# Fewer and larger image groups for the experts, and router logits taken from the first-norm rows

### Which function is being tuned?

```python
h = _L0_tok_ref(x, L0_tok_W_embed, L0_tok_b_embed, L0_tok_pos_embed)
h = jnp.concatenate([h, txt], axis=1)
h = h + _L0_attn_ref(_layernorm(h, axis=-1), L0_attn_Wq, ...)      # ends in: out @ W2
h = h + _L0_ffn_ref(_layernorm(h, axis=-1), L0_ffn_gate_w, L0_ffn_w1, L0_ffn_w2)
# _L0_ffn_ref, x is the normed h:
scores = jnp.einsum('ntd,ed->nte', x, gate_w)                      # 8 logits per token
probs = jax.nn.softmax(scores, axis=-1)
g, m = jax.lax.top_k(probs.transpose(0, 2, 1), k)                  # k = 81 tokens per expert and image
xin = x[batch_idx, m]
h = jnp.einsum('nekd,edf->nekf', xin, w1)                          # 256 -> 1024
h = jax.nn.gelu(h, approximate=False)
h = jnp.einsum('nekf,efd->nekd', h, w2)                            # 1024 -> 256
out = zeros.at[batch_idx, m].add(g[..., None] * h)
```

### What does the change do?

The group sizes go from 2, seven times 4, and 2 to 2, 4, four times 6, and 2. To make room, the gathered rows share memory with an image buffer, the weighted expert rows with the raw weights, and one of the three raw-weight buffers is dropped in favour of unused parts of the hidden buffer.

The router logits are no longer made from the second-norm rows. With a gate whose mean over the width is taken off, the logit is the product of that gate with h plus the attention's output, times the second norm's scale. The part of h comes from the turned f16 high and low first-norm rows (`route_near`, for the next image, in step 12), times the first norm's standard deviation; the attention's part comes from eight more columns in the output product, W2 times the gate. The turning of the second-norm rows, its copy, and the fp32 gate product go away. The middle token tile's output product is split in two halves that lie in two banks. `turn_output_weights` and `fold_gate` run once, at the first image.

```diff
-SIZES = (2, 4, 4, 4, 4, 4, 4, 4, 2)
+SIZES = (2, 4, 6, 6, 6, 6, 2)
...
-GAP = {1: 1, 2: 5, 3: 3, 4: 4, 5: 3, 6: 5, 7: 4, 8: 3, 9: 5, 10: 3, 11: 3, 12: 3}
-WARM = {1: 3, 2: 10, 3: 4, 4: 7, 6: 7, 7: 5, 8: 3, 10: 9, 11: 4, 12: 3}
+GAP = {1: 1, 2: 5, 3: 3, 4: 4, 5: 3, 6: 5, 7: 4, 8: 3, 9: 5, 10: 3, 11: 1, 12: 2}
+WARM = {1: 3, 2: 10, 3: 4, 4: 7, 6: 7, 7: 5, 8: 3, 10: 9, 12: 3}
 GAP_ROUTE = 6
 GAP_ROUND = 4
 GAP_REST = 8
+MIX = ((0, 2, 0, 0, D + NE), (1, 2, D + NE, 0, P), (1, 3, D + NE, P, D + NE), (2, 3, 0, 0, D + NE))
...
+        xg = xe[:, :, :].rearrange("p a w -> p (a w)").bitcast(F16)[:, 0:2 * G * 2 * D]\
+            .rearrange("p (e s d) -> p e s d", e=2, s=G)
...
-        raw3 = sb("raw3", [P, 3, WH])
+        raw2 = sb("raw2", [P, 2, WH])
+        y = raw2[:, :, :].rearrange("p a b -> p (a b)")[:, 0:2 * NC * D].rearrange("p (e c d) -> p e c d", e=2, c=NC)
 
 
 
         holes = h1[:, :, :, :, :].rearrange("p e k f n -> p e (k f n)").bitcast(F32)
-        raw = [raw3[:, k, :].rearrange("p (a b) -> p a b", a=2) for k in range(3)]
-        raw.append(holes[:, :, FO * SL // 2:FO * SL // 2 + WH // 2])
+        own = FO * SIZES[0] * CAP
+        raw = [raw2[:, k, :].rearrange("p (a b) -> p a b", a=2) for k in range(2)]
+        raw += [holes[:, k, own:own + WH].rearrange("p (a b) -> p a b", a=2) for k in range(2)]
...
+                def fold_gate():
+
+                    pe.wait_ge(c_w2T, 1)
+                    for hf in range(DH):
+                        for dh in range(DH):
+                            last = pe.matmul(pf[:, 0, NE * hf:NE * (hf + 1)], w2T[:, DH * hf + dh, :], gateT[:, dh, :],
+                                             start=dh == 0, stop=dh == DH - 1)
+                    last.then_inc(m_w2G, 1)
...
                 def mix(i):
                     pe.wait_ge(c_oT, i + 1)
-                    for c, (t0, n) in enumerate(CH):
-                        o, bank = (D * c, 2) if c < 2 else (0, 3)
+                    if i == 0:
+                        pe.wait_ge(c_w2G, 1)
+                    for c, bank, o, d0, d1 in MIX:
+                        t0 = CH[c][0]
                         for hf in range(DH):
-                            last = pe.matmul(pa[0:n, bank, o:o + D], oT[:, hf, t0:t0 + n], w2g[:, hf, :],
+                            last = pe.matmul(pa[:, bank, o:o + d1 - d0], oT[:, hf, t0:t0 + P], w2g[:, hf, d0:d1],
                                              start=hf == 0, stop=hf == DH - 1)
                     last.then_inc(M_W2, 1)
 
-                def route(i):
-                    pe.wait_ge(c_x2T, i + 1)
-                    for c in range(3):
-                        for hf in range(DH):
-                            last = pe.matmul(pa[:, 3, NE * c:NE * (c + 1)], x2T[:, hf, P * c:P * (c + 1)],
-                                             gateT[:, hf, :], start=hf == 0, stop=hf == DH - 1)
-                    last.then_inc(M_RTR, 1)
+                def route_near(i):
+
+                    pe.wait_ge(c_xT, i + 1)
+                    if i == 0:
+                        pe.wait_ge(c_gate, 4)
+                    else:
+                        pe.wait_ge(c_far, i)
+                    for c, (t0, _) in enumerate(CH):
+                        o = 2 * NE * c
+                        for k, (xp, m) in enumerate(((0, 2 * NE), (1, NE))):
+                            for hf in range(DH):
+                                last = pe.matmul(pa[:, 3, o:o + m], xT[:, xp, hf, t0:t0 + P],
+                                                 gate16[:, hf, :, :].rearrange("p k e -> p (k e)")[:, 0:m],
+                                                 start=k == 0 and hf == 0, stop=k == 1 and hf == DH - 1,
+                                                 skip_group_check=True)
+                    last.then_inc(M_NEAR, 1)
...
                         state(i)
+                        if i == 0:
+                            route_near(0)
                     elif p == 5:
                         pe.wait_ge(c_state, 2 * i + 1)
-                        if i:
-                            pe.wait_ge(c_lg, i)
+                        pe.wait_ge(c_near, i + 1)
                         scores(0, 0)
...
-                    elif p == 11:
-                        pe.wait_ge(c_xs, i + 1)
-                        turn(xs, pa, 2, True).then_inc(M_X2T, 1)
-                    elif p == 12:
-                        route(i)
+                    elif p == 12 and i + 1 < B:
+                        route_near(i + 1)
...
-                        act.wait_ge(M_X2T, i + 1)
-                        act.copy(x2T[:, :, :], pa[:, 2:4, 0:3 * P]).then_inc(c_x2T, 1)
...
+                    dve.wait_ge(c_gate, 1)
+                    dve.tensor_tensor(gateT[:, :, :], gateT[:, :, :],
+                                      pf[:, 1, DH * P:DH * P + NE].unsqueeze(1).broadcast_to([P, DH, NE]), ALU.subtract)\
+                        .then_inc(c_gate, 1)
...
-                    elif p == 12:
-                        dve.wait_ge(M_RTR, i + 1)
-                        dve.tensor_copy(lg[:, :, :, GROUP[i][1]], pa[:, 3, 0:3 * NE].rearrange("p (c e) -> p c e", c=3))\
-                            .then_inc(c_lg, 1)
+                    elif p == 12 and i + 1 < B:
+                        take_near(i + 1)
+
+                def take_near(i):
+
+                    dve.scalar_tensor_tensor(std[:, :], va[:, :], ung, rs[:, :], ALU.mult, ALU.mult).then_inc(c_std, 1)
+                    dve.wait_ge(M_NEAR, i + 1)
+                    dve.tensor_reduce(near[:, :, :], pa[:, 3, 0:6 * NE].rearrange("p (c k e) -> p c e k", c=3, k=2),
+                                      AX.X, ALU.add).then_inc(c_std, 1)
+                    dve.wait_ge(c_std, 2 * i + 2)
+                    dve.tensor_tensor(near[:, :, :], near[:, :, :], std[:, :].unsqueeze(2).broadcast_to([P, 3, NE]),
+                                      ALU.mult).then_inc(c_near, 1)
...
-                    dve.tensor_tensor(h2[0:HP, i % 2, 0:2, :],
-                                      pa[0:HP, 2, :].rearrange("p (c d) -> p c d", c=2),
-                                      h[0:HP, i % 2, 0:2, :], ALU.add)
+                    dve.tensor_tensor(h2[0:HP, i % 2, 0, :], pa[0:HP, 2, 0:D], h[0:HP, i % 2, 0, :], ALU.add)
+                    dve.tensor_tensor(h2[0:HP, i % 2, 1, :].rearrange("p (b d) -> p b d", b=2),
+                                      pa[0:HP, 2:4, D + NE:D + NE + P],
+                                      h[0:HP, i % 2, 1, :].rearrange("p (b d) -> p b d", b=2), ALU.add)
                     dve.tensor_tensor(h2[:, i % 2, 2, :], pa[:, 3, 0:D], h[:, i % 2, 2, :], ALU.add)\
                         .then_inc(c_h2, 1)
+                    dve.wait_ge(c_near, i + 1)
+                    dve.tensor_tensor(far[:, 1, :], pa[:, 3, D + NE + P:2 * D + 2 * NE - P], near[:, 1, :], ALU.add)
+                    dve.tensor_tensor(far[:, 0:3:2, :], pa[:, 2:4, D:D + NE], near[:, 0:3:2, :], ALU.add)\
+                        .then_inc(c_far, 1)
                     dve.wait_ge(c_h2, i + 1)
                     measure(h2[:, i % 2, :, :], st2, mv2, i + 1, c_st2, c_mv2)
 
                 def second_norm(i):
                     dve.wait_ge(c_mv2, i + 1)
                     inverse_root(mv2[:, :, 1], va2[:, :], rt[:, 0:3], rs2[:, :], 1.0, XS, 9 * i, c_rs2)
+                    dve.wait_ge(c_far, i + 1)
+                    dve.tensor_tensor(lg[:, :, :, GROUP[i][1]], far[:, :, :],
+                                      rs2[:, :].unsqueeze(2).broadcast_to([P, 3, NE]), ALU.mult).then_inc(c_lg, 1)
```

More of the change, by code:

```diff
@@ L375, in build @@
         wv = sb("wv", [P, DH, P])
-        w2g = sb("w2g", [P, DH, D])
-        undo = sb("undo", [P, 3])
+        w2g = sb("w2g", [P, DH, D + NE])
+        undo = sb("undo", [P, 4])
         small = sb("small", [NSMALL, P])
@@ L380, in build @@
         gateT = sb("gateT", [P, DH, NE])
-        unq, unw, unth = (undo[:, k:k + 1] for k in range(3))
+        gate16 = sb("gate16", [P, DH, 2, NE], F16)
+        mean_of = sb("mean_of", [P, P])
+        unq, unw, ung, unth = (undo[:, k:k + 1] for k in range(4))
         wsc = sb("wsc", [P, NE, 3])
@@ L419, in build @@
         xs = sb("xs", [P, 3, D])
+        std = sb("std", [P, 3])
+        near = sb("near", [P, 3, NE])
+        far = sb("far", [P, 3, NE])
         lg = sb("lg", [P, 3, NE, G])
@@ L471, in build @@
             .rearrange("p (k h n) -> p k h n", k=NR, h=DH)
-        wT = sc[:, 0, 0:2 * DH, :]
-        aam, aamr, apw, apinv, ascale = (sb("attn_" + n, [P, 2]) for n in ("am", "amr", "pw", "pinv", "scale"))
+        wT, w2T = sc[:, 0, 0:2 * DH, :], sc[:, 1, 0:2 * DH, :]
+        aam, aamr, apw, apinv, ascale = (sb("attn_" + n, [P, 3]) for n in ("am", "amr", "pw", "pinv", "scale"))
         am = sb("am", [P, 2, 4])
@@ L507, in build @@
         n_weights = 16 * (3 + 3 * HPH)
-        names = ("embed", "xT", "q", "gated", "state", "scoresA", "scoresB", "ret", "rows", "rowsT", "w2", "x2T",
-                 "router")
```

(74 more changed lines are left out.)

30 lines of the change are left out of this document (15 added, 15 removed).

### What does the profiler show before the change?

The page is one execution under the profiler, slowest core; times in us unless marked ns, Lnnn a source line. Parts: engine busy times, 40 slices in busy tenths (PEclk is TensorE's granted clock), DMA queues, the critical chain, the costliest instruction groups (busy, mean ns, idle before and its releaser), DMA issues. The chain is left out here.

```text
span 1938.6 us, 38484 instructions
## 1 busy us (share of the span) xinstructions
PE 1709.4 (88%) x15238; PEld 1319.7 (68%) x15238; DVE 1330.1 (69%) x3307; ACT 803.9 (41%) x1518; POOL 764.7 (39%) x598
## 2 busy tenths in 40 slices
PE   4877777679999999999999999999999999899886
PEld 2554666567776777777767777777776777566675
DVE  3677888977687667876687667867787557754432
ACT  0221434333443344444444444344443445355554
POOL 0101313134441654236433644256423543465454
PEclk9998988879999999999999999999999999899998
DMA  9966687759775887778775887688877875456575
GB/s 130 200 145 105 113 194 171 158 107 197 157 162 132 185 174 151 159 159 162 170 154 117 167 173 163 142 157 182 173 141 151 153 166 154 105 164 170 158 234 134
DMA packets 215470, 304.65 MB, mean 157 GB/s; under 512 B 60642, under 2 KB 189882, under 8 KB 196858
## 3 DMA queue, kind: packets, MB, share of 16 engines
q1 hardware_dynamic: 139186, 123.86, 38.3%
q10 hardware_dynamic: 20552, 135.65, 20.6%
q0 software_dynamic: 55552, 42.68, 14.0%
HBM read 242.52 MB, written 59.41 MB: 156 GB/s over the span
## 5 line engine op out<-in xcount | busy, mean ns | idle before, releaser
L865 PE MATMUL pf<-xin,wr 128*128 128x324 f16 (+1 forms) x3456 | 496.2, 289 | 48.1 <-ACT h1f L1006 43.4
L1501 POOL DMA_INDIRECT out_dram<-y,slout x200 | 349.0, 1745 | 477.5 <-ACT y L1034 343.6
L887 PE MATMUL pf<-h,wr 128*128 128x324 f16 (+1 forms) x3456 | 463.7, 289 | 0.0
L1006 ACT ACTIVATE h1f<-pf,wsc 128x324 f32<-128x324 f32 (+1 forms) x576 | 280.1, 498 | 416.9 <-PE pf L865 383.7
L865 PEld LDWEIGHTS pf<-xin,wr 128*128 128x128 f16 x3456 | 315.3, 99 | 176.1 <-ACT h1f L1006 47.9
L1346 DVE SCALAR_TENSOR_TENSOR h<-h1f,wsc,h 128x648 f16<-128x648 f32 (+1 forms) x288 | 259.4, 904 | 199.9 <-ACT h L1014 195.8
L887 PEld LDWEIGHTS pf<-h,wr 128*128 128x128 f16 x3456 | 314.9, 99 | 108.9 <-issue 3.3
L1486 POOL DMA_INDIRECT xg<-x_split,idx x256 | 280.1, 1094 | 249.9 <-DVE idx L1318 146.9
L658 PE MATMUL pa<-we,xt 128*98 128x256 f32 x768 | 175.9, 386 | 0.0
L1014 ACT ACTIVATE h<-h1f,wsc 128x648 f16<-128x648 f32 (+1 forms) x216 | 167.4, 775 | 7.0
L658 PEld LDWEIGHTS pa<-we,xt 128*98 128x98 f32 x768 | 166.1, 245 | 2.4
(11 more groups left out here) (148 smaller groups left out, 2325.6 us busy)
## 6 DMA issues: line engine op xcount, KB each, us to landing
wr<-w_split ACTq DMA_DIRECT2D x128, 1024.0 KB, 6.9
xt<-in_x_dram SPq DMA_DIRECT2D x160, 196.0 KB, 6.5
xt<-in_x_dram SPq DMA_DIRECT2D x96, 189.0 KB, 11.6
w_split<-wr SPq DMA_DIRECT2D x16, 1024.0 KB, 5.3
raw<-in_L_ffn_w_dram SPq DMA_DIRECT2D x24, 512.0 KB, 7.8
xe<-in_x_dram SPq DMA_DIRECT2D x32, 196.0 KB, 9.1
out_dram<-h SPq DMA_DIRECT2D x32, 196.0 KB
x_split<-xhl SPq DMA_DIRECT2D x32, 196.0 KB
```

Of the source, the lines that this page charges most:

```text
L865: last = pe.matmul(pf[:, m % 2, 0:n], wr[:, e % 2, 0, wp, o:o + P], xin[:, e % 2, hf, xp, 0:n], start=k == 0, stop=k == 5)
L887: last = pe.matmul(pf[:, 2 + dh, 0:n], wr[:, e % 2, 1, wp, o:o + P], hidden(e)[:, hp, f, :], start=k == 0, stop=k == 3 * FO - 1)
L1006: act.activation(h1f[:, m // 2 % 2, m % 2, 0:n], pf[:, m % 2, 0:n], ACT.Gelu, scale=wsc[:, e % NE, 0:1])\
L1501: pool.indirect_dma_start(out=out_rows, out_offset=bass.IndirectOffsetOnAxis(ap=slout[0:n, g % 2, e % NE, c:c + 1], axis=0), in_=y[0:n, e ...
```

### How long did it take before?

| what | value |
| --- | --- |
| median of 3 runs | 1936.94 us (1932.8 to 1940.5) |
| profiled execution | 1940.43 us, its span 1938.6 us |
| TensorE matmul busy | 1709.4 us, 88% of the span |
| VectorE busy | 1330.1 us, 69% |
| ScalarE busy | 803.9 us, 41% |
| GpSimd busy | 764.7 us, 39% |
| mean granted TensorE clock | 0.966 |

### What was expected?

TensorE was taken to bound the kernel where the change acts. Larger groups 36 us, fewer transposes some 3 and router net 66 sum to 105 us saved; some 15 taken back gives 1848 us, range 1812 to 1888.

### What happened to the run time?

The kernel now needs 0.59% less time.

| | before | after |
| --- | --- | --- |
| median | 1939.33 us (1932.8 to 1941.12, 6 runs) | 1928.52 us (1924.13 to 1931.39, 6 runs) |
| profiled execution's span | 1938.6 us | 1927.5 us |
| TensorE busy in the span | 1709.4 us | 1663.9 us |
| TensorE idle in the span | 229.2 us | 263.6 us |
| busy time inside half-clock stretches | 101.2 us | 153.5 us |

The ratio after to before is 0.9941, 95% interval 0.9921 to 0.996: faster by 11 us, where 91 had been forecast. The idle time is the span less the busy time, and the busy time inside half-clock stretches is added up from the trace. Its clock records are at 1.0 or 0.5 of 2.4 GHz.

What follows compares the result with a forecast made beforehand.

Steps and rivals of the forecast that it cites:

- The direction: Time of the whole kernel: faster by over 0.5% at 0.92, within 0.5% at 0.04, slower at 0.04.
- What a matmul costs: Expert products on TensorE: 158 and 93 ns for 324 and 162 columns, about 218 at 486; larger groups save 36 us.
- The router's work: Router on TensorE: xs transposes and fp32 gate product leave (93 us), smaller replacements come in; net 66 us saved.
- waits that go with the old matmuls: TensorE idle at the xs transposes (5.9 us) and the fp32 gate product (10.0 us), counted as saved.
- The small f16 matmuls: New router on TensorE: 384 matmuls replacing the old router's, about 54 ns each, 21 us.
- the enlarged output product: Output product on TensorE: halving one tile and eight more columns add about 6 us.
- What is taken back: Some 15 us off the saving: four-image experts fill six images of attention, attention chain not shorter, more small VectorE operations.
- five small operations: VectorE: about five more small operations per image, though two rounds of routing fewer; part of the 15 us taken back.
- The rival of the forecast: Attention's own chain paces at about 53 us per image; end near 1975 us; slower by over 0.5% given 0.04.
- The 50 us more of expert work behind the last image: End of the kernel, in the rival case: the last six-image group leaves 50 us more expert work.

### Why was the prediction wrong?

**The main cause.** The change does shorten TensorE's own work, by 71.7 us at full clock (1658.8 to 1587.1). 34.4 us came back as idle time and 26.2 us as matmuls run at half clock. Two things did this. The new router puts its near part (the part of the logits that comes from h) at the end of a chain on VectorE for which the scores must wait: with that part moved ahead of the state product, and nothing else but an ordering wait at two images, the changed kernel took 1898.35 us, 30 us less than the 1928.52 us of the change as made. The larger groups cost more than they save: alone on the kernel before they took 1949.17 us against 1936.42; on top of the new router, which with the old sizes took 1916.06, the loss is 6 to 12 us and not clear of the spread.

**The direction held.** A faster kernel was forecast with a chance of 0.92, and it is faster; the time lies far above the range of 1812 to 1888 us.

**What a matmul costs, the step that failed first.** The forecast divided the busy time of a group by its count, got 158 and 93 ns for 324 and 162 columns, and carried the straight line on to 218 ns at 486. Such a line has a fixed part per matmul, 23 ns in the mean of the two products, which 1536 fewer matmuls would save: 36 us. The fixed part is not there, and busy time divided by the count is not what one matmul occupies. In an unbroken run at full clock a matmul starts every 70, 137 and 205 ns for 162, 324 and 486 columns, which is 0.417 ns per column and 2 to 3 ns more. So 1536 fewer matmuls are worth about 4 us by that. The rest of the quotient was the depth of the pipeline at each run's ends, which is counted in two groups when another matmul follows at once, and stretches at half clock: a run of twelve 324-column matmuls is busy for 1.81 us, 151 ns each, and one of six for 0.99 us, 165 each. The Trainium skill, in "TensorE: Matmul & The Clock Gate", section "Wait — 56ns, not 53.3ns?", gives N divided by 2.4 GHz plus about 2.5 ns for back-to-back matmuls; the trace agrees, with 137 ns against 137.5 by that rule and 205 against 205. Measured, the sizes take 9 us (new router) to 17 us (old router) of work off TensorE, and the two expert products together only fell from 959.9 to 944.5 us of busy time, partly because more of them ran at half clock.

**The router's work, better than forecast.** Of the 66 us net that were forecast, 15.9 were waits that go with the old matmuls and 50 were work. The kernel with the new router alone has 62.9 us less TensorE work than before; some 3 us of that (an estimate, at 0.417 ns per column) are 12 of 201 clock-keeping matmuls of 512 columns that the change also drops. The small f16 matmuls occupied less than forecast (all together they are busy for 14.4 us against 21), and so did the enlarged output product: it is busy for 99.6 us against 95.6, where 6 us more were forecast.

**What is taken back, put at 15 us.** This is the largest error. The forecast counted 15.9 us of old waits as won and took 15 back, so it had idle time and clock at about nothing; they rose by 61 us. The reason given, that four images' experts must fill six images of attention, was right in kind. From image 8 to 15 idle time rose from 19 to 44 us, and when the step from four to six images was moved to image 18, the same hole (41 us idle at a clock of 0.96) came at images 20 to 27 and that from 8 to 15 vanished (20 us at 0.99). What the forecast left out is that thinner work is paid twice: the clock falls to 1.2 GHz around such waits, and what comes next runs slower. A run of twelve 486-column matmuls took 2.62 us at full clock and 4.31 us, at a mean granted clock of 0.60, after two waits of under one microsecond each. In the profiled executions with the new router, the larger sizes save 8.8 us of work and cost 19.1 us of clock and 6.4 us of idle time.

**The softmax of six images, not in the forecast either.** The turning of a six-image group's probabilities waits for an exponential that ScalarE reaches only behind four copies and a table load. It does so at images 12, 18 and 24 of the changed kernel, here the first:

```profile
638.38 0.70 ACT L1032 COPY rT<-pa 128x648 f32<-128x648 f32 x1 [0.77 <-PE pa L770]
...
640.47 1.28 ACT L1096 ACT_TABLE_LOAD   x1
641.76 0.32 ACT L1096 ACTIVATE lexp<-ldif 128x144 f32<-128x144 f32 x1
...
643.22 0.74 PE L866 MATMUL pa<-cst,prob 98*48 98x98 f32 x3 [4.91 <-DVE prob L1356]
```

Each of the three waits measured 4.91 us, and from 641.8, 942.1 and 1252.7 us on the clock was at half for 6.8 us, with 15.6 us of TensorE's busy time inside: 14.7 us of idle time and some 8 of clock cost in all. With groups of four this turning never waited, with the old or the new router; with the sizes alone it waited 14.7 us as well, and with the later step 4.9. No run took this wait away alone, so its price in the kernel's time is not shown.

**The wait of the scores was not foreseen at all.** The forecast counted the two waits that go with the old router as won and named five small operations on VectorE as extra load, not as a link. They are a link: the scores write the bank that the near logits are read from, and in program order VectorE comes to read them only after the second norm, the normalised rows and the state's mask. The scores even wait for one operation more, a small product behind that read. The timeline of the changed kernel shows one of the 19 such waits (start, duration, operation, idle before and what ended it); L810 is the small product on TensorE, L1251 and L1256 the mask, L1299 the read and L1302 the product behind it:

```profile
577.11 0.44 PE L810 MATMUL pa<-gate,xT 128*128 128x16 f16 x12
577.18 1.13 DVE L1145 TENSOR_SCALAR xs<-h,mv,rs 128x256 f32<-128x256 f32 x3
...
577.41 0.99 PE L912 MATMUL pf<-xin,wr 128*128 128x324 f16 x6
578.23 0.88 DVE L1428 SCALAR_TENSOR_TENSOR h<-h1f,wsc,h 128x648 f16<-128x648 f32 x1
...
579.04 0.68 DVE L1251 TENSOR_TENSOR sbd<-pa,cst 128x512 f32<-128x512 f32 x1
...
579.75 0.42 DVE L1256 TENSOR_TENSOR sbd<-sbd 128x256 f32<-128x256 f32 x1
579.88 0.99 PE L912 MATMUL pf<-xin,wr 128*128 128x324 f16 x6 [1.48 <-ACT h1f L1051]
...
580.89 0.22 DVE L1297 SCALAR_TENSOR_TENSOR std<-va,undo,rs 128x3 f32<-128x3 f32 x1
581.03 0.20 DVE L1299 TENSOR_REDUCE near<-pa 128x24 f32<-128x48 f32 x1
...
581.26 3.12 DVE L1302 TENSOR_TENSOR near<-near,std 128x24 f32<-128x24 f32 x1
581.99 2.34 POOL L1544 TENSOR_TENSOR xhl<-xs,xhl 128x768 f16<-128x768 f32 x1
...
584.53 1.33 PE L755 MATMUL pa<-qT,kT 32*98 32x98 f32 x24 [3.66 <-DVE near L1302]
```

TensorE had finished the small product by 577.6, VectorE read it at 581.03, and the scores began at 584.5. This wait is longer than most for a second reason: the product of L1302 took 3.12 us in place of the usual 0.18, which is 2.9 of the 3.66 us. In the changed kernel such long products make some 4 of the 42.4 us, so there the chain is the main cause; at image 9 TensorE waited 4.07 us with a product of 0.18. With the new router and the old sizes they make some 14 of 42.7 us. With the near part earlier the wait is 1.6 us, and the kernel 30 us faster; in the profiled executions it is 28 us, 14.6 us of less idle time and 16.3 us of less clock cost, against 2.6 us more work. Putting more expert work in the same place, by the old step weights, left the wait at 44.6 us and took the time to 1939.94 us.

**The rival of the forecast** was a kernel paced by attention at 53 us per image, ending near 1975 us. Up to image 8 it held: the eight images took 434 us before and 441 after, and 14 us less work for TensorE turned into 12 us more idle time and 8.5 us more clock cost. This is the router's doing, for with the sizes alone the stretch took 434 us and with the router alone 439. The 50 us more of expert work behind the last image came as well (332 us against 278). But from image 15 to 31 TensorE was busy for 787 of 828 us in the changed kernel, so there less work did mean less time: 36 us less than before.

**What stays open.** How the near part placed early and the old sizes add up was not run. What the near part costs before image 8 is small (moved earlier, it gave back 5 us there, although 25.4 of the 42.4 us of waits stood there), and what holds that stretch at 55 us per image was not looked into.

### What carries over to other kernels?

Price a matmul by the distance between starts inside an unbroken run at full clock, never by busy time over count: fewer, wider tiles with the same columns save almost nothing on a TensorE that is already streaming. When work leaves the bounding engine, ask which reader must now finish before that engine's next write to the same bank, and put the small producer and its reader early in the order. When a tile grows, follow its rarer steps too, as here the softmax of a group. Count idle time twice where it is scattered: once as itself, and once as the half clock of the work that follows.

### What did the runs show of the hardware that was not expected?

A product of 24 elements in each of 128 partitions took 3.1 us on VectorE in place of 0.18. In the kernel with the new router and the old sizes this happened at 5 of 32 images (3.09 to 3.11 us each):

```profile
L1302 DVE TENSOR_TENSOR near<-near,std x32: 182/182/3108, 53.1 to 1666.8; 128x24 f32<-128x24 f32 x32
```

(minimum, median and maximum in ns). It reads two operands from SBUF, and each time a subtraction ran on GpSimd beside it, behind the issue of an indirect DMA there, as the one of 2.34 us from 581.99 in the timeline above; the product ended within 0.1 us of it. Once in the changed kernel the subtraction (1.68 us, from 681.04) had started first, and the product, begun at 681.37, took 1.40 us and again ended within 0.1 us of it. The Trainium skill, in "SBUF — State Buffer", section "SBUF: two separate sides", says that VectorE operations with two SBUF inputs, against GpSimd operations that read SBUF, share a port pair with them under an exclusive lock and that the later one fully blocks. The ends in the trace agree with that. By the recorded starts the 3.1 us products began 0.7 us before the subtraction; a profile's spans on GpSimd are rough, so on who came first there the trace doesn't settle it. With the near part earlier the longest such product took 275 ns. So a tiny operation on a critical chain can carry the length of a GpSimd operation that nobody connected with it.

Short waits were also dearer than expected in clock: the changed kernel spent 204 us of its span at half clock against 132 before, though its idle time rose by only 34 us. In the wait shown above the clock was at 1.00 from 577.3 to 580.8 us and fell to half at 583.7, while TensorE stood, for 6.8 us.
